# Score tiles and products of an attention block in one pool of four PSUM banks

### What is the reference?

```python
x_tok = jnp.transpose(x.reshape(B, C, H * W), (0, 2, 1))      # B = 16, C = 256, H * W = 1024
res = layernorm(x_tok, norm_w, norm_b)
q = jnp.einsum('bsc,hcd->bshd', res, Q_W) + Q_b               # 8 heads, d = 32
k = jnp.einsum('bsc,hcd->bshd', res, K_W) + K_b
v = jnp.einsum('bsc,hcd->bshd', res, V_W) + V_b
qk = jnp.einsum('bshd,bthd->bhst', q, k) * scale
attn = jax.nn.softmax(qk, axis=-1)
o = jnp.einsum('bhst,bthd->bshd', attn, v)
o = jnp.einsum('bshd,hdc->bsc', o, O_W) + O_b
o = o + x_tok
m = layernorm(o, ln2_w, ln2_b)
m = jax.nn.gelu(m @ W1.T + b1, approximate=False) @ W2.T + b2
out = m + o
```

### What does the change do?

The two banks of the score tiles and the two of the products become one tensor of four banks. When the program is written, `place` walks through all score tiles and products in order and gives each the bank that is free first, by an assumed time of holding (`HOLD`, in positions). On PE, `wait_bank` waits for the reader of what lay in that bank before: an exponential, or the reader of a product. In the prologue, products have banks 2 and 3. `PLAN` has new positions for nearly all work, with the same tasks. The rest is renaming of the tiles.

```diff
-AUX = 2
+BANKS = 4
+
+HOLD = {"T": 2, "V_": 2, "QK": 3, "O": 2, "W1": 2, "W2": 2, "MEAN": 3, "VAR": 6, "SUM": 3, "NM": 2}
...
 PLAN = {
-    (0, 1): ["PV0", "PM1_0", "PM1_1"], (1, 2): ["SUM3", "MEAN1_0"], (1, 3): ["ADD0_1", "SQ1_0", "DIV3", "PV1"],
-    (2, 3): ["MEAN1_1", "PV2", "ADD0_2"], (3, 0): ["PS1_0"], (3, 3): ["SQ1_1", "PS1_1", "PV3", "PV4"],
-    (4, 0): ["ADD0_3"], (4, 1): ["O0"], (4, 3): ["VAR1_0", "ADD0_4"], (5, 1): ["PM2_0", "NORM1_0", "ADD0_5", "O1"],
...
+    (0, 1): ["PM1_0", "PM1_1"], (0, 3): ["ADD0_1", "PV0"], (1, 2): ["SUM3"], (1, 3): ["PV1", "DIV3"],
+    (2, 0): ["MEAN1_0"], (2, 1): ["PS1_0", "PV2", "SQ1_0"], (2, 2): ["MEAN1_1", "ADD0_2"],
+    (2, 3): ["SQ1_1", "PV3", "PS1_1", "ADD0_3"], (3, 0): ["ADD0_4", "O0", "PM2_0"], (3, 2): ["ADD0_5"],
...
-    product_number = {}
-    for task in PROLOGUE:
-        product_number[-1, task] = len(product_number)
+    free_at, tenant, products_in = [0] * BANKS, [None] * BANKS, [0] * BANKS
+    bank_of, before, product_count = {}, {}, {}
+
+    def place(name, kind, now, banks):
+        bank = min(banks, key=lambda i: free_at[i])
+        free_at[bank] = max(free_at[bank], now) + HOLD[kind]
+        bank_of[name], before[name], tenant[bank] = bank, tenant[bank], name
+        if kind != "T":
+            products_in[bank] += 1
+            product_count[name] = products_in[bank]
+
+    def kind_of(task):
+        return next(k for k in HOLD if task.startswith(k))
+
+    for n, task in enumerate(PROLOGUE):
+        place((-1, task), kind_of(task), 3 * n - 3 * len(PROLOGUE), range(BANKS_T, BANKS))
     for b in range(B + 1):
         for s, j in positions:
+            now = COL_TILES * (SLOTS * b + s) + j
+            if has(b, "attend"):
+                place((b, s, j), "T", now, range(BANKS))
             for task in planned(b, s, j):
                 if task.startswith(PRODUCTS):
-                    product_number[b, task] = len(product_number)
+                    place((b, task), kind_of(task), now, range(BANKS))
...
-        return product_number[b, task] % AUX, product_number[b, task] // AUX + 1
+        return bank_of[b, task], product_count[b, task]
...
-        scores_t = psum("scores_t", [P, BANKS_T, HALF])
         scores_q = psum("scores_q", [P, BANKS_Q, HALF])
         pv = psum("pv", [P, HALF])
-        aux_ps = psum("aux_ps", [P, AUX, HALF])
+        shared = psum("shared", [P, BANKS, HALF])
...
+            def wait_bank(name):
+
+                if before[name] is not None and len(before[name]) == 2:
+                    wait_used(pe, aux(*before[name]))
+                elif before[name] is not None:
+                    n, s, j = before[name]
+                    pe.wait_ge(exp_ready, COL_TILES * (SLOTS * n + s) + j + 1)
+
             def aux_task(task, b, n):
 
                 bank, count = aux(b, task)
-                at_least(pe, aux_used[bank], count - 1)
-                dst = aux_ps[:, bank, :]
+                wait_bank((b, task))
+                dst = shared[:, bank, :]
...
-                i = COL_TILES * s + j
-                before = i - BANKS_T
-                if before < 0:
-                    before = max(m for m in range(-BANKS_T, 0) if (COL_TILES * SLOTS + m) % BANKS_T == i % BANKS_T)
-                at_least(pe, exp_ready, COL_TILES * SLOTS * b + before + 1)
-                mm(scores_t[:, i % BANKS_T, :], k_stack[0:STACK + 1, g * COL_TILES + j, t * P:(t + 1) * P],
+                wait_bank((b, s, j))
+                mm(shared[:, bank_of[b, s, j], :], k_stack[0:STACK + 1, g * COL_TILES + j, t * P:(t + 1) * P],
                    q_stack[0:STACK + 1, g * COL_TILES + j, half[h]], True, True).then_inc(scores_t_ready, 1)
```

More of the change, by code:

```diff
@@ L228, in build @@
         tiles_added = sem("tiles_added")
-        aux_ready = [sem(f"aux_ready{i}") for i in range(AUX)]
-        aux_used = [sem(f"aux_used{i}") for i in range(AUX)]
+        aux_ready = [sem(f"aux_ready{i}") for i in range(BANKS)]
+        aux_used = [sem(f"aux_used{i}") for i in range(BANKS)]
         attended_ready = sem("attended_ready")
@@ L447, in inverse_deviation @@
                 wait_product(act, var)
-                rstd = aux_ps[:, var[0], :]
+                rstd = shared[:, var[0], :]
                 nc.scalar.activation(rstd, rstd, ACT.Ln, bias=eps[:, 0:1]).then_inc(log_ready, 1)
@@ L456, in inverse_sum @@
                 wait_product(act, sums)
-                nc.scalar.activation(recip, aux_ps[:, sums[0], :], ACT.Ln).then_inc(aux_used[sums[0]], 1)
+                nc.scalar.activation(recip, shared[:, sums[0], :], ACT.Ln).then_inc(aux_used[sums[0]], 1)
                 wait_used(act, sums)
@@ L463, in copy_v @@
                 nc.scalar.activation(v_tok[par][:, 2 * i:2 * i + 2, :].rearrange("p a c -> p (a c)"),
-                                     aux_ps[:, made[0], :], ACT.Copy, scale=1.0 / W_SCALE).then_inc(aux_used[made[0]], 1)
+                                     shared[:, made[0], :], ACT.Copy, scale=1.0 / W_SCALE).then_inc(aux_used[made[0]], 1)
             def z_hi(b, h):
@@ L475, in qk_hi @@
                 bias = (bq, bk)[which]
-                nc.scalar.activation(parts[which][0][:, g, half[h]], aux_ps[:, made[0], :], ACT.Identity,
+                nc.scalar.activation(parts[which][0][:, g, half[h]], shared[:, made[0], :], ACT.Identity,
                                      bias=bias[:, g:g + 1]).then_inc(hi_ready, 1)
@@ L503, in exponential @@
                         wait_product(act, aux(b, f"SUM{(u - 1) % UNITS}"))
-                nc.scalar.activation(expo[:, s % RING, j, :], scores_t[:, (COL_TILES * s + j) % BANKS_T, :], ACT.Exp,
+                nc.scalar.activation(expo[:, s % RING, j, :], shared[:, bank_of[b, s, j], :], ACT.Exp,
                                      scale=SCALE).then_inc(exp_ready, 1)
@@ L545, in centre @@
                 for k in range(KB):
-                    last = nc.vector.tensor_tensor(xc[:, k, half[h]], src[:, k, half[h]], aux_ps[:, mean[0], :],
+                    last = nc.vector.tensor_tensor(xc[:, k, half[h]], src[:, k, half[h]], shared[:, mean[0], :],
                                                    ALU.subtract)
@@ L554, in normalise @@
                 for k in range(KB):
-                    last = nc.vector.tensor_tensor(xc[:, k, half[h]], xc[:, k, half[h]], aux_ps[:, var[0], :], ALU.mult)
+                    last = nc.vector.tensor_tensor(xc[:, k, half[h]], xc[:, k, half[h]], shared[:, var[0], :], ALU.mult)
                 last.then_inc(aux_used[var[0]], 1)
@@ L561, in qk_lo @@
                 bias = (bq, bk)[which]
-                nc.vector.scalar_tensor_tensor(parts[which][1][:, g, half[h]], aux_ps[:, made[0], :], bias[:, g:g + 1],
+                nc.vector.scalar_tensor_tensor(parts[which][1][:, g, half[h]], shared[:, made[0], :], bias[:, g:g + 1],
                                                parts[which][0][:, g, half[h]], ALU.add, ALU.subtract
@@ L569, in take_max @@
                 dve.wait_ge(scores_q_ready, k + 1)
-                nc.vector.tensor_reduce(maxima[:, at:at + n], {"q": scores_q, "t": scores_t}[banks][:, 0:n, :], AX.X,
+                nc.vector.tensor_reduce(maxima[:, at:at + n], {"q": scores_q, "t": shared}[banks][:, 0:n, :], AX.X,
                                         ALU.max).then_inc(max_ready, 1)
@@ L582, in make_shift @@
                 wait_product(dve, turned)
-                nc.vector.tensor_scalar(shift[g][:], aux_ps[0:COL_TILES * KT, turned[0], 0:P], -1.0 / SHIFT_UNIT, None,
+                nc.vector.tensor_scalar(shift[g][:], shared[0:COL_TILES * KT, turned[0], 0:P], -1.0 / SHIFT_UNIT, None,
                                         ALU.mult).then_inc(aux_used[turned[0]], 1)
@@ L594, in add_to_y @@
                 wait_product(dve, made)
-                nc.vector.scalar_tensor_tensor(y[:, k, half[h]], aux_ps[:, made[0], :], bias[:, k:k + 1], y[:, k, half[h]],
+                nc.vector.scalar_tensor_tensor(y[:, k, half[h]], shared[:, made[0], :], bias[:, k:k + 1], y[:, k, half[h]],
                                                ALU.add, ALU.add).then_inc(aux_used[made[0]], 1)
@@ L600, in to_hidden @@
                 wait_product(dve, made)
-                nc.vector.tensor_scalar(hidden[:, k, half[h]], aux_ps[:, made[0], :], bb1[:, k:k + 1], None, ALU.add
+                nc.vector.tensor_scalar(hidden[:, k, half[h]], shared[:, made[0], :], bb1[:, k:k + 1], None, ALU.add
                                         ).then_inc(aux_used[made[0]], 1)
@@ L650, in _ @@
             for t, turned in ((0, w1t), (1, w2t)):
-                last = nc.vector.tensor_copy(turned[:].rearrange("p k c -> p (k c)"), scores_t[:, t, :])
+                last = nc.vector.tensor_copy(turned[:].rearrange("p k c -> p (k c)"), shared[:, t, :])
             last.then_inc(setup_dve, 1)
@@ L717, in aux_task @@
                         for j in range(COL_TILES):
```

(10 more changed lines are left out.)

### What does the profiler show before the change?

One profiled execution on the slowest core, in us unless ns is written; L12 is line 12 of the kernel. 1 busy time (PEld: TensorE's weight loads), 2 busy tenths in 40 slices (PEclk: granted clock), 3 DMA queues, 4 the chain that ended last, 5 costly groups with the idle time before them and its releaser, 6 DMA issues.

```text
span 2492.2 us, 31801 instructions
## 1 busy us (share of the span) xinstructions
PE 2243.2 (90%) x11856; PEld 708.2 (28%) x11856; DVE 1695.2 (68%) x1460; ACT 1562.2 (63%) x2657; POOL 1852.3 (74%) x529
## 2 busy tenths in 40 slices
PE   5698998999999998999999999898998989899788
PEld 3222332323223232332323223232322323233222
DVE  6765767767676676767676676666667667676765
ACT  2466666757666666666666666666666666666464
POOL 2487979788796987879798796987878798797200
PEclk7799999999999999999999999999999999999999
DMA  3111011111111111111111101212111121101101
GB/s 85 26 43 43 25 36 60 27 60 43 47 30 35 54 41 60 32 34 54 26 60 43 54 24 40 63 26 60 39 41 40 26 60 43 60 8 36 43 1 51
DMA packets 65733, 104.58 MB, mean 42 GB/s; under 512 B 23856, under 2 KB 24624, under 8 KB 65584
## 3 DMA queue, kind: packets, MB, share of 16 engines
q1 hardware_dynamic: 65584, 102.57, 14.4%
HBM read 35.14 MB, written 16.78 MB: 21 GB/s over the span
## 4 chain that ended last, share of the span: by engine, by line
PE 67%; DVE 17%; ACT 11%; issue 4%; POOL 0%; DMA 0%; DVEq 0%; ACTq 0%
PE aux_ps L694 30%; PE pv L694 16%; PE scores_t L694 14%; DVE maxima L570 11%; ACT expo L504 8%; PE scores_q L694 7%; DVE x L546 2%; DVE x L555 2%; ACT aux_ps L449 1%; ACT k_hi L476 1%; DVE exp_sum L334 1%; DVE k_lo L562 1%; DVE q_lo L562 1%; ACT q_hi L476 0%; ACT attended L457 0%
## 5 line engine op out<-in xcount | busy, mean ns | idle before, releaser
L504 ACT ACTIVATE expo<-scores_t 128x512 f32<-128x512 f32 x2048 | 1141.9, 594 | 541.1 <-PE scores_t L694 531.8
L334 POOL TENSOR_TENSOR exp_sum<-exp_sum,expo 128x2048 f32<-128x2048 f32 x300 | 1357.9, 4526 | 61.2 <-ACT expo L504 34.0
L570 DVE TENSOR_REDUCE maxima<-scores_q 128x3 f32<-128x1536 f32 x695 | 1187.0, 1708 | 306.5 <-PE scores_q L694 302.8
L694 PE MATMUL scores_t<-q_stack,k_stack 97*128 97x512 f16 x2048 | 722.6, 389 | 102.5 <-ACT expo L504 76.8
L334 POOL TENSOR_TENSOR exp_sum<-expo 128x2048 f32<-128x2048 f32 x60 | 271.4, 4523 | 394.9 <-ACT expo L504 394.9
L694 PE MATMUL pv<-expo,v_tok 128*32 128x512 f32 x4096 | 550.4, 622 | 0.0
L694 PEld LDWEIGHTS scores_t<-q_stack,k_stack 97*128 97x128 f16 x2048 | 182.5, 97 | 789.5 <-ACT expo L504 460.7
L694 PE MATMUL scores_q<-k_hi,q_hi 32*128 32x512 f16 x2023 | 276.8, 389 | 96.6 <-DVE maxima L570 90.0
L694 PEld LDWEIGHTS scores_q<-k_hi,q_hi 32*128 32x128 f16 x2023 | 74.3, 91 | 370.1 <-issue 347.9
L694 PE MATMUL aux_ps<-pair_sum,mean_ones 128*128 128x512 f32 x256 | 141.6, 637 | 15.3 <-POOL pair_sum L320 13.2
L694 PEld LDWEIGHTS pv<-expo,v_tok 128*32 128x32 f32 x4096 | 89.0, 110 | 195.6 <-issue 145.3
(11 more groups left out here) (91 smaller groups left out, 1921.4 us busy)
## 6 DMA issues: line engine op xcount, KB each, us to landing
x<-in_x_dram SPq DMA_DIRECT2D x16, 1024.0 KB, 4.8
q_stack<-q_hi SPq DMA_DIRECT2D x256, 64.0 KB, 2.0
k_stack<-k_hi SPq DMA_DIRECT2D x256, 64.0 KB, 2.0
y<-in_x_dram SPq DMA_DIRECT2D x16, 1024.0 KB, 5.0
out_dram<-y SPq DMA_DIRECT2D x32, 512.0 KB, 2.8
k_stack<-k_lo SPq DMA_DIRECT2D x128, 64.0 KB, 2.0
q_stack<-q_lo SPq DMA_DIRECT2D x128, 64.0 KB, 2.0
expo<-in_L_conv_W_dram SPq DMA_DIRECT2D x2, 256.0 KB, 4.0
```

The costliest lines, as they stand in the source:

```text
L334: add(exp_sum[:], first, expo[:, t % RING], ALU.add).then_inc(tiles_added, 1)
L504: nc.scalar.activation(expo[:, s % RING, j, :], scores_t[:, (COL_TILES * s + j) % BANKS_T, :], ACT.Exp, scale=SCALE).then_inc(exp_ready, 1)
L570: nc.vector.tensor_reduce(maxima[:, at:at + n], {"q": scores_q, "t": scores_t}[banks][:, 0:n, :], AX.X, ALU.max).then_inc(max_ready, 1)
L694: return nc.tensor.matmul(dst, lhs, rhs, start=start, stop=stop, skip_group_check=True)
```

### How long did it take before?

| | before |
|---|---|
| time, median of 3 runs | 2495.7 us (2494.34 to 2496.39) |
| time of the profiled execution | 2494.32 us |
| its span in the trace | 2492.2 us |
| PE busy | 2243.2 us, 90% |
| PE weight loads (PEld, overlap PE) | 708.2 us, 28% |
| DVE busy | 1695.2 us, 68% |
| ACT busy | 1562.2 us, 63% |
| POOL (GpSimd) busy | 1852.3 us, 74% |
| chain of waits, by engine | PE 67%, DVE 17%, ACT 11%, issue 4% |
| mean granted clock of PE | 0.972 of full speed |

### What happened to the run time?

New time over old: 0.970, so faster.

The changed kernel takes 2422.9 us (median of 4 runs, 2412.12 to 2427.52), beside 2496.05 us before in the same comparison: a ratio of 0.970 (95% interval 0.9668 to 0.9733), or 73 us less. The profiled execution took 2427.52 us, with a span of 2425.5 us.

A forecast was written before the change was run, and what follows sets the result against it. PE was taken to bound the steps, busy 133.25 of 145 us. Of at most 16 us per image from waits for exponentials, about a fifth, 3.5 us, would return: 2495.7 - 56 = 2440 us, range 2390 to 2500 us.

The forecast's parts named there:

- The bound and the mechanism: Repeated steps: PE busy 133.25 of 145 us; PE and ACT stall each other; four shared banks let PE run further ahead.
- 0.32 us per wait: PE's score matmul after three maxima matmuls: 0.15 us idle plus about 0.17 us of overlap lost, per wait for exponentials.
- a bound of 16 us per image: PE's waits for exponentials: 204 in four images cost 65 us, at most 16 us per image, some 260 over 16.
- a fifth of it: Share of PE's wait bound expected back: 3.5 us per image, 56 us in all, as other waits stay.
- the next limit: GpSimd (POOL), with 118 us of work per 145 us, limits the steps next after PE.
- The strongest way to a slower kernel: Score tiles wait for late DVE product readers: 0.1 us for each of 608 products, about 2525 us; chance of slower 0.18.

### Why was the prediction right, and where its size was off?

**The bound and the mechanism.** The prediction said that PE bounds the steps, that PE and ACT hold each other up because score tiles have only two banks, and that with four shared banks PE could be further ahead. Right: PE's idle time ahead of score tiles fell from 21.8 to 2.6 us in four images. The sharing does this by itself: with four shared banks and the old positions it was 3.0 us. The new positions alone, with the banks as before, brought it to 14.8 us only, and so did the changed kernel with its score tiles held to two banks: 14.6 us, and 2487.4 us instead of 2422.9 us.

**The main cause of the outcome.** The changed kernel is faster because PE no longer waits for exponentials ahead of score tiles (21.8 to 2.6 us in four images), and the new positions keep PE from losing that time again to GpSimd and DVE. The 73 us (2496.05 to 2422.9 us) are a joint effect. Shared banks alone, with the old positions, made the kernel slower (2512.0 us), and so did the new positions alone, with the banks as before (2507.5 us). Sharing takes PE's waits for exponentials away; the new positions take away part of what PE then runs into. With the old ones PE arrived at the sums before GpSimd had finished its additions (12.6 us idle ahead of sum products in four images, 3.1 us before), and waited longer for the reduction of the maxima (27.4 us, 16.5 us before); with the new ones these are 6.2 and 21.2 us. With GpSimd adding only half of each tile of exponentials, sharing at the old positions gained 33 us (2462.1 to 2428.9 us), and the new positions 65 us more (2364.2 us). So the late additions hid the gain of sharing, but they are not all that the positions mend. For the rest the rows point to the waits for the maxima: between these last two kernels PE's idle time ahead of them fell from 30.4 to 21.4 us in four images, some 36 us over 16 as an estimate. No run changed that wait alone, so this part stays open.

**The term that was mis-sized.** The prediction took 0.32 us per wait (0.15 us of idle time and 0.17 us of lost overlap), a bound of 16 us per image, and then a fifth of it, 3.5 us per image and 56 us in all, giving 2440 us. The measured step is 4.2 us shorter, 67 us over 16 images by the spans and 73 us by the medians: 2422.9 us. The fifth was a guess; a bit more than a quarter came back. It is 3.1 us per image of idle time and 1.1 us of closer matmuls. The bound itself was too high: it charged 0.15 us of idle time to each of 204 waits of weight loads, 31 us in four images, while PE in all idled 21.8 us ahead of score tiles. Of these 21.8 us nearly all came back (19.2), and 7.8 us went again ahead of maxima and sums. The time lies within the range of 2390 to 2500 us, but that the fifth of a bound came out near it is in part luck.

**What the sum left out.** It treated the new positions as neutral and gave the whole gain to the sharing. Without them there is none. It named GpSimd as the next limit, at 118 us in 145, rightly but without a price: with GpSimd adding only half of each tile of exponentials, the last image's step began 24 us earlier in the kernel before, 41 us earlier in the changed one and 71 us earlier with shared banks and old positions (that step itself is left out, as DVE makes its additions). It also left out PE's clock, whose mean was 0.9675 of full speed instead of 0.974.

**The strongest way to a slower kernel.** That was tiles inheriting banks from products whose reader on DVE is late, at about 2525 us; its own price, a tenth of a microsecond for each of 608 products, is 61 us and gives 2440 + 61 = 2501 us. It stayed small in the changed kernel: 2.6 us on PE in four images. A loss that sharing did bring in a run is the opposite one, products that inherit banks from tiles: with products held to two of the four banks PE idled 15.5 us in four images for exponentials ahead of means, output projection and q, and the kernel took 2512.2 us.

### What carries over to other kernels?

When two rings of buffers become one pool, check both directions: what a tile inherits from a product, and what a product inherits from a tile; widening one side while the other stays narrow lost the whole gain here. Expect that an engine which is let loose runs into the next one, so look at each wait's real length to the engine behind it (GpSimd was busy for 118 of 145 us here) and move the work together with the buffers. Where one side of a pool is held to some of its buffers, count which ones the placement then gives to the other side: here tiles held to two banks left the products only the other two. Time the two halves of such a change apart before dropping it: each half alone looked like a loss of 0.4 to 0.7%.

### What did the runs show of the hardware?

PE's granted clock fell to half around some stalls, and matmuls there took longer. Busy times and clock (the column behind POOL) around the 1.49 us stall of the changed kernel, in stretches of 2 us:

```profile
core 0: us, PE busy (x) PEld busy (x) DVE busy (x) ACT busy (x) POOL busy (x), PEclk, DMA share, GB/s
950.00:952.00 2.00, 1.04 (x6) 0.22 (x4) 1.42 (x2) 1.62 (x3) 2.00 (x1) 1.00 0.41 98
952.00:954.00 2.00, 1.38 (x12) 0.61 (x16) 0.61 (x1) 0.00 (x0) 2.00 (x3) 0.83 0.43 105
954.00:956.00 2.00, 2.00 (x9) 0.10 (x1) 0.00 (x0) 0.34 (x1) 0.98 (x1) 0.50 0.29 68
956.00:958.00 2.00, 2.00 (x14) 0.61 (x14) 1.26 (x1) 1.37 (x3) 0.52 (x1) 0.81 0.42 101
958.00:960.00 2.00, 1.88 (x12) 0.36 (x10) 2.00 (x4) 1.20 (x2) 2.00 (x1) 1.00 0.44 107
```

The clock was 1.00 while PE was busy 1.04 of 2 us, then went to 0.50, that is 1.2 of 2.4 GHz, for the 2 us from 954 us on, in which PE was busy throughout, and was back at 1.00 from 958 us on. Eight sum matmuls took 2.01 us there, and 1.07 us at 809.65 us, in an earlier image at full clock. Not each stall did it: one of 1.79 us, at 808.79 us, left the clock at full.

The runs of one and the same kernel give a rough idea of what the clock is worth. With the tiles in two banks, the run with a mean granted clock of 0.969 took 2483.68 us and that with 0.958 took 2504.8 us; the changed kernel took 2412.12 us at 0.972 and 2427.52 us at 0.963. That is 1.7 to 1.9 us for each 0.001. The other kernels' runs lie closer together and scatter around it: products held to two banks took 2507.77 us at 0.963 and 2515.14 us at 0.960, which is 2.5 us for each 0.001, shared banks with old positions 2510.35 us at 0.954 and 2513.82 us at 0.951, which is 1.2 us, and the new positions alone were slower at the higher clock (2505.28 us at 0.957, 2510.16 us at 0.959). By 1.8 us, as a rough estimate from these rows, the clock took some 39 us of the kernel with shared banks and old positions (0.9525 beside 0.974 before), 29 us of the one with new positions alone (0.958), and 12 us of the changed one (0.9675). By the same estimate, either half alone would at the clock of the kernel before have been about 20 us faster than it, and not slower; by 1.2 us it would be some 10 us. That the stalls cause the fall is read from where it happens and is not shown; no run changed the clock alone.

The Trainium skill, "TensorE: Matmul & The Clock Gate", section "A second HAM failure mode: psum-queue depth-cycling", tells of a kernel that cycles through PSUM banks and idles briefly between groups of matmuls, so that the clock swings between half and full rate. This case agrees on the swing: the clock is 0.50 in the stretch from 954 us and 1.00 in that from 958 us, though the stall ahead of it ended with GpSimd's addition, at 952.52 us, and not with a bank.
